# Issuing the first weight tile on ScalarE's DMA queue instead of SyncE's, in a four-layer gated attention kernel

## The chip, the cores and the metric

The kernel runs on the 8 cores of one Trainium2 chip. Each core computes 2 of the 16 batches with its own inputs and a full copy of the weights; the cores don't talk to each other. The metric is the device time of the slowest core in microseconds (us), median of several runs.

## The reference

Four layers, each of a cross-attention of x on a fixed context and a feed-forward part, both added to x with a gate. x and the context are 16 x 64 x 512 in float32.

```
x = x + tanh(g_xattn[0]) * L0_xattn(layernorm(x), ctx)   # 32 heads of 128, 4 KV heads, keys from [ctx, latents]
x = x + tanh(g_ffn[0])   * L0_ffn(layernorm(x))          # SwiGLU with dynamic int8 quantisation
x = x + tanh(g_xattn[1]) * L1_xattn(layernorm(x), ctx)   # 32 heads, 8 KV heads, RoPE, mask
x = x + tanh(g_ffn[1])   * L1_ffn(layernorm(x))          # base projection and 8 mixed LoRA experts
x = x + tanh(g_xattn[2]) * L2_xattn(layernorm(x), ctx)   # 16 heads of 96, 4 KV heads
x = x + tanh(g_ffn[2])   * L2_ffn(layernorm(x))          # base projection and top-2 LoRA experts
x = x + tanh(g_xattn[3]) * L3_xattn(layernorm(x), ctx)   # autocorrelation by Fourier transforms
x = x + tanh(g_ffn[3])   * L3_ffn(layernorm(x))          # SwiGLU, 1376 wide
```

What the change touches is the very start: LayerNorm of x, the transposes of x and of the context, and `V = [ctx, layernorm(x)] @ Wv` of layer 0, the first product.

## The kernel before

All tensors have 128 rows (partitions). A core's 2 x 64 rows of x are one tile of 128 x 512. The weights are one long array in DRAM, cut into tiles of mostly 128 x 2048 float32 (1024 KB). A tile is transferred into one of 7 buffers `raw`, and then split in two parts for precise products: ScalarE (ACT) copies it rounded to `split` (step `HI`, line 1015), VectorE (DVE) subtracts that from the tile (step `LO`, line 1209). TensorE (PE) multiplies with both parts. A step of one half of a tile is written `hi` or `lo`, of a whole tile `HI` or `LO`.

The order on every engine is fixed by a text of words that the program walks through; every engine executes its own part of each word in this order and waits on semaphores for the others. It begins:

```
START = """LN:a0 LO TURN:a0 WARM:q1:8:9 hi TURN:ctx HI LO lo SPREAD:ctx LO WARM:q1:5:103 lo hi LO WARM:q1:7:102 hi LO HI VALUES:0:0 hi
    VALUES:0:1 LO HI"""
```

`LN:a0` is the LayerNorm of x (VectorE and GpSimd), its result is `zn`. `TURN:a0` is its transpose on PE by the identity matrix `ident` (line 655) and the copy into `hid` by ScalarE and VectorE. `WARM` is filler: products of ident with itself (line 642), 8, 5 and 7 of them, each in two records. `TURN:ctx` transposes the context, `SPREAD:ctx` copies it beside the latents in `hid` (line 1041). `VALUES:0:0` and `VALUES:0:1` are the first products with weights (line 623), both with tile 0, which is Wv of layer 0. `LN`, `TURN:a0` and the fillers wait for the semaphores `loaded["x"]` and `loaded["ident"]`, `TURN:ctx` waits for `loaded["ctx"]`, the first `hi` on ScalarE for `tile_in[0]`.

Every transfer is issued by SyncE (SP), on one queue. `INPUTS` says before which weight tile each other input is issued: x and ident before tile 0, ctx and gates before tile 1, pos, rope and mask before tile 8. From tile 7 on SyncE waits before an issue until VectorE has split the tile that was in that buffer (line 552 is the issue).

Of the kernel before, what the change touches and what calls it, by code (L numbers as in the profile page):

```python
# [17 lines left out]
P = 128  # L18
# [382 lines left out]
def build(nc, dram, y):  # L401
    steps, tiles, last_use = plan()
    tile_at = {name: i for i, (name, _) in enumerate(tiles)}
    number, events = dict.fromkeys(ENGINES, 0), {}
    for step in steps:
# [11 lines left out]
    def at(who, step, event):  # L417

        if step[0] in ("HI", "LO") and (who, step, event) not in events:
            step = step[:2] + (1 if step[2] == 2 else 2,)  # L420
        return events[who, step, event]

    with ExitStack() as ctx:
        def sb(name, cols, dt=F32, stack=ctx):
            return stack.enter_context(nc.sbuf_tensor(name, [P, cols], dt))

        def sem(name):
            return ctx.enter_context(nc.semaphore(name))
# [4 lines left out]
        tile_in = [sem("tile_in%d" % i) for i in range(RAW_SLOTS)]  # L433
# [9 lines left out]
        raw = [sb("raw%d" % i, TILE) for i in range(RAW_SLOTS)]  # L443
# [78 lines left out]
        def counter(me):  # L522

            count = [0]

            def one(step, event):
                count[0] += 1
                assert events[me, step, event] == count[0], (me, step, event)
                return 1

            return one
# [3 lines left out]
        @block.sync  # L535
        def _(sp):
            waiting = list(INPUTS)
            offset = 0
            for i in range(len(tiles) + 1):
                while waiting and (waiting[0][3] <= i or i == len(tiles)):  # L540
                    name = waiting.pop(0)[0]
                    if name == "fourier":

                        sp.wait_ge(dve_done, at("dve", ("DOWN0",), "x"))
                    sp.dma_start(loads[name], dram[name]).then_inc(loaded[name], 16)
                if i == len(tiles):
                    break
                slot, cols = i % RAW_SLOTS, tiles[i][1]
                if i >= RAW_SLOTS:

                    sp.wait_ge(dve_done, at("dve", ("LO", i - RAW_SLOTS, 1), "lo"))
                sp.dma_start(raw[slot][:, 0:cols], dram["weights"][offset:offset + P * cols].rearrange("(p c) -> p c", p=P)
                             ).then_inc(tile_in[slot], 16)
                offset += P * cols
            sp.wait_ge(dve_done, at("dve", ("ADD3",), "x"))
            sp.dma_start(y, x[:, :]).then_inc(stored, 16)
            for e in ENGINES:
                sp.wait_ge(done[e], number[e])
            sp.wait_ge(stored, 16)
# [6 lines left out]
        def _(pe):  # L566
# [68 lines left out]
            def warm(step):  # L635

                _, name, n, _ = step
                if step == next(s for s in steps if s[0] == "WARM"):
                    pe.wait_ge(loaded["ident"], 16)
                bank_free(step, name)  # L640
                for i in range(n):
                    pe.matmul(bank[name][:, 0:P], ident[:, :], ident[:, :], start=True, stop=True)  # L642
# [34 lines left out]
            def keys(step):  # L677
                _, lay, h = step
                tokens(lay)
                w, w_lo = tile_hi(tiles_of(step)[0][0])  # L680
                o = "q%d" % (h % 2)
                bank_free(step, o)
                n, hd = G * HD[lay], HD[lay]
                if lay == 1:

                    three(bank[o][:, :], [[ctxTv[:, a, k, :] for a in range(2)] for k in range(KC)],
                          [[w[:, a, k * n:(k + 1) * n] for a in range(2)] for k in range(KC)], rhs_lo=w_lo).then_inc(pe_done, one(step, "made"))
                    return
                for i in range(2):
                    c = (2 * h + i) * hd  # L690
                    mm = three(bank[o][0:hd, i * 2 * P:(i + 1) * 2 * P], [[w[:, a, k * n + c:k * n + c + hd] for a in range(2)] for k in range(KC)],
                               [[both_of[:, a, k, :] for a in range(2)] for k in range(KC)], lhs_lo=w_lo)
                mm.then_inc(pe_done, one(step, "made"))
# [315 lines left out]

        @block.scalar  # L1010
        def _(act):
            one = counter("act")

            def copy(dst, src, step, event, **scaled):
# [756 lines left out]
```

## Time and profile before

| | us |
|---|---|
| median of 3 runs | 311.55 (311.26 to 311.59) |
| the profiled execution | 310.99 |
| its span on the slowest core, core 5 | 309.2 |
| spans of the other cores | 306.3 to 308.4 |
| PE busy | 288.4 |
| DVE busy | 245.0 |
| ACT busy | 200.0 |

The profile records one execution. All its times are from the first instruction of a core; the rows are of core 5, the slowest, if nothing else is said. A row of the timeline gives start, length, engine, line, operation, what is written and read, how often, and in brackets how long the engine stood idle before and what ended that. PEld is PE's loading of weights, SPq the issuing of transfers by SyncE. "Landing" is when a transfer's semaphore is complete.

### The profile page before, as it was taken

The numbers are of one execution on the slowest core, as the hardware profiler recorded it, in microseconds if no ns is written. First come the engines' busy times: TensorE is split into PE (matmuls) and PEld (weight loads), VectorE is DVE, ScalarE is ACT, GpSimd is POOL, SyncE is SP. The second block draws the span as 40 slices with busy tenths as digits, with TensorE's granted clock in tenths as the row PEclk, the third lists the DMA queues.
The fourth block names the chain that finished last, engine by engine and source line by source line (L and its number), as shares of the span: only waits on it lengthen the run. The fifth ranks groups of instructions, "written<-read, shape, count | busy, mean of one in ns | idle before, by whom it ended". The sixth has DMA issues, their size and how long they took to land.

```text
span 309.2 us, 4535 instructions; the slowest of 8 cores (306.3 to 309.2 us)
## 1 busy us (share of the span) xinstructions
PE 288.4 (93%) x1586; PEld 243.2 (79%) x1586; DVE 245.0 (79%) x379; ACT 200.0 (65%) x382; POOL 59.5 (19%) x50
## 2 busy tenths in 40 slices
PE   1999999999999897999999999999998887799997
PEld 2889888888887685878888888789997655488886
DVE  2476899799689897999979598567377788798992
ACT  2577898898864754679876885134698951565650
POOL 0000023121432222258233400000023101100000
PEclk9999999999999997999999999799999999999999
DMA  5999999999999485689945959533653688302000
GB/s 169 320 322 337 331 335 336 331 338 342 306 328 301 140 260 184 219 259 272 309 141 220 290 141 298 206 122 138 191 169 137 213 252 268 136 2 102 0 3 34
DMA packets 11111, 68.04 MB, mean 220 GB/s; under 512 B 1360, under 2 KB 1744, under 8 KB 4048
## 3 DMA queue, kind: packets, MB, share of 16 engines
q1 hardware_dynamic: 11088, 67.74, 67.4%
q8 instruction: 13, 0.21, 0.3%
q14 instruction: 10, 0.08, 0.1%
HBM read 67.47 MB, written 0.26 MB: 219 GB/s over the span
## 4 chain that ended last, share of the span: by engine, by line
PE 77%; DVE 10%; ACT 4%; DMA 3%; issue 3%; POOL 2%; SPq 0%; POOLq 0%; ACTq 0%; DVEq 0%
PE bank_q L623 21%; PE bank_o L623 21%; PE bank_s L759 5%; PE bank_q L605 5%; PE bank_s L623 5%; PE bank_v L780 5%; DVE split L1209 3%; DMA ctx_sb<-in_ctx 3%; PE bank_t L738 3%; PE bank_p L768 3%; ACT split L1015 2%; PE bank_v L642 1%; POOL prob L1590 1%; DVE x_sb L1203 1%; ACT prob L1086 1%
## 5 line engine op out<-in xcount | busy, mean ns | idle before, releaser
L1209 DVE TENSOR_TENSOR split<-raw,split 128x1024 fp32r<-128x1024 f32 (+4 forms) x94 | 147.7, 1589 | 9.5 <-ACT split L1015 9.4
L1015 ACT ACTIVATE split<-raw 128x1024 fp32r<-128x1024 f32 (+5 forms) x99 | 121.0, 1250 | 14.2 <-DMA raw<-in_weights 6.9
L623 PE MATMUL bank_o<-split,OT 128*128 128x512 f32 (+1 forms) x240 | 60.7, 404 | 0.0
L623 PE MATMUL bank_q<-split,hid 128*128 128x512 f32 (+1 forms) x240 | 58.7, 393 | 0.0
L623 PEld LDWEIGHTS bank_o<-split,OT 128*128 128x128 f32 (+1 forms) x240 | 44.2, 189 | 9.8 <-DVE OT L1341 0.2
L623 PEld LDWEIGHTS bank_q<-split,hid 128*128 128x128 f32 x240 | 43.7, 188 | 8.2
L1590 POOL TENSOR_TENSOR prob<-prob,sinv 128x512 f32<-128x512 f32 (+1 forms) x20 | 25.4, 1270 | 111.0 <-DVE sinv L1334 111.0
L1086 ACT ACTIVATE prob<-bank_s,bias 128x128 f32<-128x128 f32 (+1 forms) x80 | 26.6, 347 | 9.3 <-DVE bias L1325 9.3
L1574 POOL TENSOR_TENSOR qn<-rotary 128x512 f32<-128x512 f32 x9 | 17.9, 1994 | 29.5 <-DVE rotary L1288 29.5
L780 PE MATMUL bank_v<-PT,V 128*128 128x256 f32 (+1 forms) x80 | 20.8, 382 | 0.8 <-ACT PT L1015 0.8
L759 PE MATMUL bank_s<-KT,QT 128*128 128x128 f32 (+2 forms) x160 | 20.6, 272 | 0.0
L759 PEld LDWEIGHTS bank_s<-KT,QT 128*128 128x128 f32 (+1 forms) x160 | 19.8, 191 | 0.7 <-issue 0.3
L605 PE MATMUL bank_q<-split,hid 128*128 128x512 f32 (+2 forms) x72 | 18.1, 402 | 2.2 <-DVE hid L1249 1.2
L605 PEld LDWEIGHTS bank_q<-split,hid 128*128 128x128 f32 x72 | 13.5, 204 | 6.1 <-ACT hid L1015 2.3
L1325 DVE TENSOR_REDUCE bias<-bank_s 128x4 f32<-128x512 f32 (+1 forms) x20 | 11.6, 578 | 7.9 <-PE bank_s L759 7.9
L1341 DVE TENSOR_TENSOR OT<-bank_v,OT 128x512 fp32r<-128x512 f32 (+1 forms) x20 | 13.7, 683 | 5.0 <-ACT OT L1015 4.8
L780 PEld LDWEIGHTS bank_v<-PT,V 128*128 128x128 f32 (+1 forms) x80 | 14.0, 184 | 3.3 <-ACT PT L1015 1.0
L1086 ACT ACTIVATION_READ_ACCUMULATOR prob<-bank_s,bias 128x1 f32 x80 | 16.5, 206 | 0.0
L1628 POOL TENSOR_TENSOR ln<-ln,lnp 128x1 f32<-128x1 f32 x8 | 4.4, 554 | 61.2 <-DVE ln L1229 61.2
L1015 ACT ACTIVATE OT<-bank_v 128x512 fp32r<-128x512 f32 (+1 forms) x20 | 12.0, 600 | 5.2 <-PE bank_v L780 5.2
L623 PE MATMUL bank_s<-split,hid 128*128 128x512 f32 (+2 forms) x72 | 15.1, 360 | 0.0
L1015 ACT ACTIVATE PT<-bank_p 128x512 f32<-128x512 f32 x20 | 12.1, 605 | 2.4 <-PE bank_p L768 2.3
(230 smaller groups left out, 381.7 us busy)
## 6 DMA issues: line engine op xcount, KB each, us to landing
raw<-in_weights SPq DMA_DIRECT2D x54, 1024.0 KB, 8.7
raw<-in_weights SPq DMA_DIRECT2D x7, 768.0 KB, 6.4
inv<-in_ffn SPq DMA_DIRECT2D x1, 1152.0 KB, 23.5
four<-in_fourier SPq DMA_DIRECT2D x1, 832.0 KB, 9.3
rope_sb<-in_rope SPq DMA_DIRECT2D x1, 512.0 KB, 19.6
raw<-in_weights SPq DMA_DIRECT2D x1, 512.0 KB, 11.6
raw<-in_weights SPq DMA_DIRECT2D x1, 384.0 KB, 9.2
route_sb<-in_route SPq DMA_DIRECT2D x1, 324.0 KB, 7.8
```

Of the source, the lines that this page charges most:

```text
L605: mm = pe.matmul(out, rows[k][a], columns[k][b], start=a == b == k == 0, stop=a == 1 and k == n - 1)
L623: mm = pe.matmul(out, lhs[i][a], rhs[i][b], start=first and i == a == b == 0, stop=last and i == len(lhs) - 1 and (a, b) == passes[2][:2])
L738: mm = pe.transpose(bank["t"][0:hd, c * P:(c + 1) * P], qn[g % 2][:, c * hd:(c + 1) * hd], ident[:, :])
L759: mm = pe.matmul(bank[o][:, t * n:(t + 1) * n], QT[g % 2][0:hd, t * P:(t + 1) * P], KT[0:hd, k0:k0 + n], start=lay != 1, stop=lay != 1 or ...
L780: mm = pe.matmul(bank["v"][0:hd, b * n:(b + 1) * n], V[:, v0:v0 + hd], PT[:, b * n:(b + 1) * n], start=True, stop=True)
L1015: act.activation(dst, src, ACT.Copy, **scaled).then_inc(act_done, one(step, event))
L1086: ins = act.activation(dst, bank["s%d" % (g % 2)][:, t * n:(t + 1) * n], ACT.Exp, bias=bias[:, c:c + 1], scale=-1.0, accum_out=ssum[:, c:c ...
L1209: dve.tensor_tensor(w[:, 1, half(i, h)], raw[i % RAW_SLOTS][:, half(i, h)], f(w[:, 0, half(i, h)]), ALU.subtract).then_inc(dve_done, one(s ...
L1325: dve.tensor_reduce(bias[:, c:c + G], bank["s%d" % (g % 2)][:, 0:G * n].rearrange("p (t k) -> p t k", t=G), AX_X, ALU.min).then_inc(dve_do ...
L1341: dve.tensor_tensor(lo, bank["v"][0:hd, :].rearrange("p (b g q) -> p b g q", b=BC, g=G), f(hi), ALU.subtract).then_inc(dve_done, one(step, ...
L1574: pool.tensor_tensor(dst[:, :], turned[0][:, :], turned[1][:, :], ALU.add).then_inc(pool_done, one(step, "out"))
L1590: pool.tensor_tensor(pr, pr, inv, ALU.mult).then_inc(pool_done, one(step, "p"))
```

## The change

The transfer of weight tile 0 is no longer issued by SyncE between ident and ctx, but by ScalarE as its first instruction. Buffer, size, source and semaphore stay the same.

```diff
@@ -546,6 +546,9 @@
                 slot, cols = i % RAW_SLOTS, tiles[i][1]
+                if i == 0:
+                    offset += P * cols
+                    continue
                 if i >= RAW_SLOTS:
@@ -1009,6 +1012,9 @@
         @block.scalar
         def _(act):
+            cols = tiles[0][1]
+            act.dma_start(raw[0][:, 0:cols], dram["weights"][0:P * cols].rearrange("(p c) -> p c", p=P)).then_inc(tile_in[0], 16)
+
```

The queue of SyncE at the start of the program, before; `raw` are the buffers of the weight tiles:

```order
L545 DMA x_sb<-in_x 128x512
L545 DMA ident_sb<-in_ident 128x128
L552 DMA raw<-in_weights 128x2048
L545 DMA ctx_sb<-in_ctx 128x512
L545 DMA gates_sb<-in_gates 128x16
L552 DMA raw<-in_weights 128x2048 x7
```

and after:

```order
L545 DMA x_sb<-in_x 128x512
L545 DMA ident_sb<-in_ident 128x128
L545 DMA ctx_sb<-in_ctx 128x512
L545 DMA gates_sb<-in_gates 128x16
L555 DMA raw<-in_weights 128x2048 x7
```

ctx and all later transfers moved up by one place. ScalarE's instructions at the start, before:

```order
L1010 UNCONDITIONAL_BRANCH
L1015 ACT_TABLE_LOAD
L1015 ACTIVATE hid<-bank_t 128x2x128
L1015 ACTIVATE hid<-bank_p 128x2x128
L1015 ACTIVATE split<-raw 128x1024
```

and after:

```order
L1013 UNCONDITIONAL_BRANCH
L1016 DMA raw<-in_weights 128x2048
L1021 ACT_TABLE_LOAD
L1021 ACTIVATE hid<-bank_t 128x2x128
L1021 ACTIVATE hid<-bank_p 128x2x128
L1021 ACTIVATE split<-raw 128x1024
```

The issue stands ahead of the load of the function table; the rest keeps its order.

## Rows read from the trace of the kernel before

**Rows 1.** The page: busy time by engine, and the chain's share by engine

```profile
PE 288.4 (93%) x1586; PEld 243.2 (79%) x1586; DVE 245.0 (79%) x379; ACT 200.0 (65%) x382; POOL 59.5 (19%) x50
...
PE 77%; DVE 10%; ACT 4%; DMA 3%; issue 3%; POOL 2%; SPq 0%; POOLq 0%; ACTq 0%; DVEq 0%
```

**Rows 2.** The chain in order of time, 0 to 50 us: start, length, what

```profile
1.63 0.42 SPq L552
...
2.09 8.76 DMA ctx_sb<-in_ctx
...
11.55 2.68 PE bank_q L642 x24
14.23 5.61 PE bank_s L623 x24
```

**Rows 3.** Timeline of core 5, 0 to 16 us

```profile
0.72 1.28 ACT L1015 ACT_TABLE_LOAD   x1 [0.72 <-PEq L1765]
...
3.73 0.69 DVE L1226 BATCH_NORM_STATS2 ln<-x_sb 128x6 f32<-128x512 f32 x1 [2.88 <-DMA x_sb<-in_x]
...
6.19 0.66 PE L655 MATMUL bank_t<-ident_sb,zn 128*128 128x128 f32 x2 [6.19 <-DVE zn L1233]
...
6.89 0.38 ACT L1015 ACTIVATE hid<-bank_t 128x256 fp32r<-128x256 f32 x1 [4.88 <-PE bank_t L655]
7.07 3.42 PE L642 MATMUL bank_q<-ident_sb 128*128 128x128 f32 x16
...
10.21 1.06 ACT L1015 ACTIVATE split<-raw 128x1024 fp32r<-128x1024 f32 x1 [2.52 <-DMA raw<-in_weights]
...
10.90 0.44 PE L655 MATMUL bank_t<-ident_sb,ctx_sb 128*128 128x128 f32 x2 [0.41 <-DMA ctx_sb<-in_ctx]
...
12.87 1.06 ACT L1041 ACTIVATE hid<-ctxT 128x1024 fp32r<-128x1024 f32 x1
```

**Rows 4.** Waits of PE, 0 to 100 us: total, times, longest

```profile
PE bank_t L655 <- DVE zn L1233: 6.2, 1, 6.2
PE bank_t L655 <- DMA ctx_sb<-in_ctx: 0.4, 1, 0.4
```

**Rows 5.** The timeline's transposes of ctx on core 2, then core 4

```profile
11.00 0.44 PE L655 MATMUL bank_t<-ident_sb,ctx_sb 128*128 128x128 f32 x2 [0.70 <-DMA ctx_sb<-in_ctx]
...
11.12 0.69 PE L655 MATMUL bank_t<-ident_sb,ctx_sb 128*128 128x128 f32 x2
```

**Rows 6.** DMA issues: queue, count, KB each, us from issue to landing

```profile
x_sb<-in_x SPq DMA_DIRECT2D x1, 256.0 KB, 3.0
ctx_sb<-in_ctx SPq DMA_DIRECT2D x1, 256.0 KB, 8.8
...
ident_sb<-in_ident SPq DMA_DIRECT2D x1, 64.0 KB, 2.7
```

**Rows 7.** Windows: from:to, length, PE, PEld, DVE, ACT, POOL, PEclk, DMA share, GB/s

```profile
0.00:2.00 2.00, 0.00 (x0) 0.00 (x0) 0.06 (x1) 1.28 (x1) 0.19 (x4) 1.00 0.03 7
2.00:3.00 1.00, 0.00 (x0) 0.00 (x0) 0.00 (x0) 0.00 (x1) 0.00 (x0) 1.00 0.90 277
3.00:5.00 2.00, 0.00 (x0) 0.00 (x0) 1.03 (x3) 0.00 (x0) 0.09 (x1) 1.00 0.79 198
5.00:6.00 1.00, 0.00 (x0) 0.00 (x0) 0.50 (x1) 0.00 (x0) 0.46 (x1) 1.00 0.44 127
6.00:8.00 2.00, 1.81 (x9) 1.84 (x10) 0.66 (x3) 0.77 (x2) 0.00 (x0) 1.00 0.89 274
13.00:14.00 1.00, 1.00 (x13) 1.00 (x11) 0.99 (x1) 0.92 (x1) 0.00 (x0) 1.00 1.09 344
```

**Rows 8.** DMA queue in 1.6:2.6 (x), then 3.3:5: packets, MB, share of 16 engines

```profile
q1 hardware_dynamic: 76, 0.16, 56.3%
...
q1 hardware_dynamic: 42, 0.34, 82.9%
```

**Rows 9.** What SyncE's queue waited for, whole span

```profile
SPq L552 <- DVE split L1209: 210.4, 50, 16.7
```

## The prediction

> **What bounds the kernel now.** I read the page first. TensorE (PE) is busy 93% of a span of 309.2 us, and the chain of work that ended last is 77% PE [rows 1]. So what decides is when PE may begin and whether it then runs without gaps. From the chain in order of time, the start of the program [rows 2]: the chain follows SyncE's issues, then the landing of ctx (2.09 to 10.85 us), the transposes of ctx, 24 filler matmul records, and from 14.23 us the first product with weights. The reader is to see there that ctx ends the wait, and not the first weight tile. From the timeline of the same stretch [rows 3]: x has landed at 3.73 us, LayerNorm takes from there to 6.19 us, PE transposes, runs 16 filler records to 10.49 us, and waits 0.41 us for ctx. So two things reach the same point nearly together: ctx at 10.85 us, and a chain that begins with the landing of x and is done at 10.49 us. From the waits of PE between 0 and 100 us [rows 4]: 6.2 us for the normalised x, 0.4 us for ctx, nothing else. A later start is therefore nowhere swallowed by a wait in this stretch; it goes on to the end.
>
> **The budget at the start.** PE's first transpose needs zn (x landed, plus 6.19 - 3.73 = 2.46 us) and the identity matrix, ident. From the start of the first transpose to the end of the 16 fillers it is 10.49 - 6.19 = 4.30 us. This chain has 10.90 - 10.49 = 0.41 us to spare on the core profiled. On core 2 it has 0.7 us, and on core 4 PE's wait for ctx isn't listed at all [rows 5]. What comes earlier than this gives at most 0.41 us; what makes x or ident later than this costs all of it.
>
> **Part 1: the issue leaves SyncE's queue.** One issue of weights is taken out between ident and ctx: ctx and all behind it are issued 2.09 - 1.63 = 0.46 us earlier. The gates, the other weight tiles and all other loads stand behind it on that queue. From tile 7 on SyncE waits for free buffers, 210.4 us in total [rows 9], so nothing is gained there. Landing, not issue, is what takes the time: ctx is issued at 2.09 us and needs 8.8 us [rows 6].
>
> **Part 2: the issue appears on ScalarE's queue, as the first thing.** The tile's issue costs 0.42 us on SyncE (1.63 to 2.05 us in the chain [rows 2]); I take the same on ScalarE. It moves the load of ScalarE's function table (1.28 us from 0.72 us) to about 1.15 to 2.4 us. ScalarE's first real work is at 6.89 us [rows 3], so this is hidden behind the wait for x and costs nothing, with 4.5 us of cover.
>
> **Part 3: what the first tile does for those who wait for it.** ScalarE waits for it 2.52 us and takes it up at 10.21 us [rows 3]; behind this stand the copies of ctx, which need PE's transposes at 10.90 us anyway. The first product needs the spread copy, which follows at 12.87 us. With the tile at 6 us instead of 10, ScalarE's 1.06 us copy would be done before PE has turned ctx, and PE's fillers would still end 0.41 us earlier at best. So the most that the tile's early landing brings is the 0.41 us above, if ctx lands early too.
>
> **Part 4: what the first tile does to x and ident.** This is the term that decides. Before, the order on one queue was x (256 KB), ident (64 KB), the tile (1024 KB), ctx (256 KB). x took 3.0 us from issue to landing and ident 2.7 us [rows 6], with nothing beside them. Now a megabyte is issued in the same moment as x, and ident is issued 0.4 us behind both. The trace of before has one queue only, and so doesn't show how two share; I bound it from both sides.
>
> The DMA's rate in the first microseconds [rows 7]: summed over the windows (length times GB/s), 0.29 MB by 3.0 us, 0.69 by 5, 0.81 by 6, 1.36 by 8. In the window before 2 us the DMA is 3% busy, so x's first rows move from about 1.9 us. x and ident are 0.33 MB, with the tile 1.38 MB, which is reached at 8.05 us. x's 0.26 MB are moved by 2.9 us and landed at 3.7 us, 0.8 us later; the tile landed at 10.2 us, 2.15 us behind its bytes. The DMA isn't fast here: 44% busy between 5 and 6 us. So the tile takes long wherever it stands, and whoever is behind it waits long.
>
> - Lower bound, the queues are served in the order of issue: x first, then the tile, then ident. x isn't later. ident lands with 1.38 MB, at 8.05 + 0.8 = 8.85 us, against the 6.19 us at which PE needs it: 2.7 us later, less 0.41 us of slack gives +2.3 us. With the lag of the tile, 2.15 us, it is +3.6 us.
> - Upper bound, packet by packet in turn. In the window of x alone 76 packets took 56.3% of 16 engines for 1 us, 0.12 us each; in the window of the tile 42 packets took 82.9% of 16 engines for 1.7 us, 0.54 us each [rows 8]. Both have 128 rows. In turns x's last row is through after 128 x (0.12 + 0.54) / 16 = 5.3 us, from 1.9 us that is 7.2 us, landed at 8.0 us. PE starts at 8.0 + 2.46 = 10.5 us: 4.3 us later, less 0.41: +3.9 us. With a lag of 2.15 us in place of 0.8 it is +5.2 us.
>
> A value below nothing is excluded but for the 0.41 us of slack, since no byte in front of x is taken away. I take the middle of the two first values, (2.3 + 3.9) / 2 = +3.1 us, since x is issued in the same moment as the tile and has small rows: a part of it will be through before the tile's rows come. ctx then is no wait: PE reaches it at 10.49 + 3.5 = 14.0 us, and ctx has no more bytes ahead of it than before, when it landed at 10.85 us.
>
> The Trainium skill, "DMA: Bandwidth & Descriptors", section "Issuing engines are not separate DMA queues", says that transfers started by different engines run on the same 16 DMA engines and interleave, and that issuing from several engines saves only the sequencer's time. That speaks against this change: by it the gain is the 0.46 us of issue at most, and the interleaving is the upper bound above. No trace here has two load queues at once, so it isn't shown yet.
>
> **What a later start does after that.** ScalarE's and VectorE's work on the weights comes behind the spread copy in their order, so they start later too, while tiles 1 to 6 land as before. From 11 to 100 us PE has no wait [rows 4], and SyncE waits for free buffers and not the other way [rows 9]; the DMA has room later in the program. I see no place where the delay would be caught up: its share that arrives is 1. There is no new late comer: 3.1 us go to the end.
>
> **Sum.** 309.2 + 3.1 = 312.3 us of span. The profiled execution took 310.99 us, 1.8 us around its span, and lies 0.56 us under the median of 311.55. On the median: 311.55 + 3.05 = **314.6 us**.
>
> **The rivals.**
> - **x waits for the whole tile.** If turns are by row and the tile's slow rows lag as before, or ScalarE's issue gets in first, x lands with the tile's last bytes: 7.9 + 0.8 = 8.7 to 10 us. Then PE starts at 11.1 to 12.5 us, and the time is +4.5 to +5.9 us: 316.0 to 317.4 us. For it: rows of the tile take 4.5 times those of x. Against it: x is issued first or at once.
> - **Nothing moves (also: the change doesn't do what it says).** ScalarE's issue reaches the DMA engines only after x and ident, from 1 us later on. Then the tile stands where it stood, third. PE's start is unchanged, and the time is 311.1 to 311.6 us. For it: x's rows are all moved by 2.9 us, so a delay of 1.2 us is enough. Against it: ScalarE's first instruction starts at 0.72 us [rows 3], and SyncE's first issue, two places of 0.46 us ahead of 1.63 us [rows 2], at about 0.7 us.
> - **Faster.** The second queue fills the time in which the DMA idles (44% busy from 5 to 6 us), x is not touched, ctx lands early. Then the wait of 0.41 us goes and no more, as PE's fillers are the next to be late: 311.1 us on the profiled core. Over 0.62 us needs x itself to be earlier, or a core with more slack to be the slowest: 310.6 us. Little speaks for it.
> - **Slower by little.** Sharing, but at the full rate of later windows (344 GB/s [rows 7]): 1.38 MB need 4.0 us from 1.9 us, so x and ident land at 6.7 us at the latest. If x comes that late, PE starts at 9.2 us: +3.0 - 0.41 = +2.6 us. If only ident does, it is 0.5 us behind its need: +0.1 us. The middle is +1.3 us: 312.9 us.
>
> **How the numbers follow.** Forecast with its bounds (+2.3 to +3.9 us, 313.8 to 315.5): 0.42. x with the whole tile: 0.17. Slower by little (under +2.3 us): 0.18. Nothing moves: 0.16. Faster by over 0.2%: 0.07. 0.2%, 0.62 us, is about what a measurement of this kernel can tell from no change. Slower by over 0.2%: 0.42 + 0.17 + 0.17 = 0.76; within 0.2%: 0.17; faster: 0.07. The range holds 8 in 10: from 311.0 us, which takes in the case that nothing moves, to 316.9 us, most of the case of the whole tile.
>
> **What would show each step.** In the profile after: the landing of x, about 7 us instead of 3.73 (VectorE's first statistics); ident's, 9 instead of 3.9; PE's first transpose at about 9.6 instead of 6.19 us; no wait of PE for ctx; ScalarE's copy of the tile no longer waiting for DMA behind PE; the first product at about 17 instead of 14.0 us; PE without waits from there to 100 us. The forecast is wrong if x lands before 4.5 us and ident before 6 us. If they land late and the time doesn't follow, then the step that nothing is caught up has failed.

## The result and the profile after

| kernel | slowest core, median | ratio to before, 95% interval |
|---|---|---|
| before | 311.38 us (310.98 to 311.59) | |
| after | 313.69 us (312.67 to 314.23) | 1.0073 (1.0056 to 1.0089) |

The change costs 2.3 us (1.7 to 2.8 by the interval). The forecast was 314.6 us, slower with 0.76, and the range 311.0 to 316.9 us holds the time. The profile shows that two of its terms were off, and that their errors have opposite signs.

The page of the kernel after, to be set beside [rows 1]:

```profile
span 311.9 us, 4535 instructions; the slowest of 8 cores (309.0 to 311.9 us)
...
PE 287.0 (92%) x1586; PEld 242.8 (78%) x1586; DVE 245.8 (79%) x379; ACT 199.8 (64%) x382; POOL 58.9 (19%) x50
...
q1 hardware_dynamic: 10944, 66.69, 65.1%
q10 hardware_dynamic: 144, 1.05, 1.4%
...
PE 75%; DVE 13%; ACT 4%; POOL 3%; DMA 3%; issue 2%; POOLq 0%; ACTq 0%; DVEq 0%
```

The span of the slowest core is 2.7 us longer (311.9 against 309.2 us). A second load queue, q10, has appeared, with 1.05 MB: that is tile 0. So the change does what it says, and the rival that it doesn't falls. Who now heads the start is told by the chain in order of time (start, length, what), beside [rows 2]:

```profile
0.73 8.05 DMA x_sb<-in_x
...
16.55 2.68 PE bank_q L645 x24
19.23 5.61 PE bank_s L626 x24
```

ctx is gone from the chain, x has taken its place, with 8.05 us. What stood at 14.23 us now stands at 19.23 us. The timeline of core 5 (columns as in [rows 3]):

```profile
0.72 0.41 ACTq L1016 DMA_DIRECT2D raw<-in_weights  x1
0.73 0.38 SPq L545 DMA_DIRECT2D x_sb<-in_x  x1
...
1.16 1.28 ACT L1021 ACT_TABLE_LOAD   x1 [1.16 <-PEq L1771]
8.80 0.69 DVE L1232 BATCH_NORM_STATS2 ln<-x_sb 128x6 f32<-128x512 f32 x1 [7.95 <-DMA x_sb<-in_x]
...
11.26 0.66 PE L658 MATMUL bank_t<-ident_sb,zn 128*128 128x128 f32 x2 [11.26 <-DVE zn L1239]
...
12.66 1.05 ACT L1021 ACTIVATE split<-raw 128x1024 fp32r<-128x1024 f32 x1
...
15.55 0.63 PE L658 MATMUL bank_t<-ident_sb,ctx_sb 128*128 128x128 f32 x2
```

Both queues issue in the same moment, 0.72 and 0.73 us, and the load of the function table moves by 0.44 us as forecast. But VectorE's first statistics wait for x until 8.80 us instead of 3.73 us [rows 3], and everything on PE comes 5.07 us later. ScalarE's copy of the tile, and PE's transposes of ctx, no longer wait for a transfer (no bracket in their rows). PE's waits between 0 and 100 us are down to one, against two in [rows 4]:

```profile
PE bank_t L658 <- DVE zn L1239: 11.3, 1, 11.3
```

The issues of transfers (queue, count, KB each, us from issue to landing), beside [rows 6]:

```profile
raw<-in_weights ACTq DMA_DIRECT2D x1, 1024.0 KB, 8.6
...
x_sb<-in_x SPq DMA_DIRECT2D x1, 256.0 KB, 8.1
ctx_sb<-in_ctx SPq DMA_DIRECT2D x1, 256.0 KB, 8.8
...
ident_sb<-in_ident SPq DMA_DIRECT2D x1, 64.0 KB, 8.7
```

x needs 8.1 us instead of 3.0, ident 8.7 instead of 2.7; the tile lands at about 9.3 us, 0.9 us earlier than the 10.2 us of before. Why x is late is in the packets. The DMA queues of core 5 from 1.8 to 2.8 us, then from 3.8 to 4.8, then from 4.8 to 5.8 us (packets, MB, share of 16 engines; a packet of data is a row of a transfer), and below them the windows of the first 8 us (columns as in [rows 7]):

```profile
q10 hardware_dynamic: 12, 0.10, 57.0%
q1 hardware_dynamic: 26, 0.05, 42.8%
...
q10 hardware_dynamic: 28, 0.23, 78.0%
q1 hardware_dynamic: 25, 0.05, 17.0%
...
q10 hardware_dynamic: 24, 0.20, 125.8%
q1 hardware_dynamic: 24, 0.05, 31.9%
```

```profile
2.00:3.00 1.00, 0.00 (x0) 0.00 (x0) 0.00 (x0) 0.44 (x1) 0.00 (x0) 1.00 0.92 150
3.00:5.00 2.00, 0.00 (x0) 0.00 (x0) 0.00 (x0) 0.00 (x0) 0.00 (x0) 1.00 0.89 262
5.00:6.00 1.00, 0.00 (x0) 0.00 (x0) 0.00 (x0) 0.00 (x0) 0.00 (x0) 1.00 1.37 195
6.00:8.00 2.00, 0.00 (x0) 0.00 (x0) 0.00 (x0) 0.00 (x0) 0.00 (x0) 1.00 0.76 196
```

At first x gets ahead: 26 rows of x (2 KB each) for 12 rows of the tile (8 KB each), and 25 for 18 in the microsecond behind. From then on they advance nearly row for row, 25 for 28 and 24 for 24. x and the tile have 128 rows each, so x is through only when the tile nearly is: its last row starts at 7.60 us, when 107 of the tile's rows have started (107 to 123 on the eight cores). Before, x's rows moved at 76 in a microsecond [rows 8]. On core 5 the second queue brings no more bytes either: 150 GB/s instead of 277 from 2 to 3 us, and by 8 us about 1.26 MB (0.15 + 0.52 + 0.20 + 0.39) against 1.36 MB before. Over the eight cores it is about as much as before, 1.45 against 1.39 MB in the mean, and x is late on each of them (7.7 to 9.1 us). The Trainium skill, "DMA: Bandwidth & Descriptors", section "Issuing engines are not separate DMA queues", has it that such transfers share the same 16 engines and interleave and that a second issuing engine saves sequencer time only. The trace agrees with both halves, and adds the price.

**All cores.** The table has the means over the 8 cores of one profiled execution each, in us from a core's first instruction. "First product" is marked by PE's record 44, counted from 0, a filler that starts 0.4 us (four records) ahead of the first product itself in both kernels and in all others here but e5, e6 and e7; "rest" is from there to the start of the last matmul; a half-clock stretch is one of 3.4 us in which PE is granted 0.50 of its clock.

| profiled kernel | x landed | PE's first transpose | first product | last matmul | rest | half-clock stretches, all cores |
|---|---|---|---|---|---|---|
| before | 3.86 | 6.33 | 13.83 | 305.80 | 291.97 | 9 |
| after | 8.41 | 10.89 | 18.17 | 308.88 | 290.71 | 4 |

The start is 4.3 us later in the mean, the end only 3.1 us. So 1.3 us are made up behind the first product, where the prediction saw no place for it. The experiments go after both: what makes x late, and what gives a part back. In most executions of e1, e2 and e6, in some of e7 and in all of e4 some cores were granted a lower clock over tens of microseconds; for times only the other executions are used below (for e4 the other six cores), and the landings of e1 are from an execution in which this began at 25 us, behind them.

### The profile page after: what moved, and what is told of

The parts are those of the page before. It is cut to its first block, busy times and chain, and to the rows that moved or that the text cites. A ratio compares the mean times of both kernels' runs of the same rounds, so it can differ in the third digit from the quotient of the medians.

```text
span 311.9 us, 4535 instructions; the slowest of 8 cores (309.0 to 311.9 us)
## 1 busy us (share of the span) xinstructions
PE 287.0 (92%) x1586; PEld 242.8 (78%) x1586; DVE 245.8 (79%) x379; ACT 199.8 (64%) x382; POOL 58.9 (19%) x50
## 3 DMA queue, kind: packets, MB, share of 16 engines
q10 hardware_dynamic: 144, 1.05, 1.4%
## 4 chain that ended last, share of the span: by engine, by line
PE 75%; DVE 13%; ACT 4%; POOL 3%; DMA 3%; issue 2%; POOLq 0%; ACTq 0%; DVEq 0%
PE bank_q L626 21%; PE bank_o L626 19%; PE bank_s L762 5%; DVE split L1215 5%; PE bank_s L626 5%; PE bank_q L608 5%; PE bank_v L783 4%; DMA x_sb<-in_x 3%; PE bank_t L741 3%; PE bank_p L771 2%; PE bank_q L645 2%; ACT split L1021 1%; PE bank_v L645 1%; POOL prob L1596 1%; DVE x_sb L1209 1%
## 5 line engine op out<-in xcount | busy, mean ns | idle before, releaser
L626 PEld LDWEIGHTS bank_q<-split,hid 128*128 128x128 f32 x240 | 43.7, 188 | 8.1
L608 PE MATMUL bank_q<-split,hid 128*128 128x512 f32 (+2 forms) x72 | 16.5, 376 | 2.2 <-DVE hid L1255 1.2
L608 PEld LDWEIGHTS bank_q<-split,hid 128*128 128x128 f32 x72 | 12.4, 188 | 5.7 <-ACT hid L1021 2.3
L658 PE MATMUL bank_t<-ident_sb,zn 128*128 128x128 f32 x12 | 2.7, 313 | 14.1 <-DVE zn L1239 11.3
```

The lines of the kernel that those rows point to most:

```text
L608: mm = pe.matmul(out, rows[k][a], columns[k][b], start=a == b == k == 0, stop=a == 1 and k == n - 1)
L626: mm = pe.matmul(out, lhs[i][a], rhs[i][b], start=first and i == a == b == 0, stop=last and i == len(lhs) - 1 and (a, b) == passes[2][:2])
```

## The experiments

Times of whole kernels are medians of the slowest core, ratios are to the kernel before run beside them.

### What makes x late

**e1: the tile first, on the one queue.** From the kernel before; tile 0 goes ahead of x, all on SyncE.

```diff
+            sp.dma_start(raw[0][:, 0:tiles[0][1]], dram["weights"][0:P * tiles[0][1]].rearrange("(p c) -> p c", p=P)
+                         ).then_inc(tile_in[0], 16)
...
+                if i == 0:
+                    offset += P * cols
+                    continue
```

> One queue again, SyncE's, but in the order tile 0, x, ident, ctx. Theory A (two queues take turns row by row, so the last row of x goes with the last row of the tile): standing behind the tile costs about what standing beside it costs. x, issued 0.45 us later than in the changed kernel, lands at 8.7 to 9.3 us (8.80 in the changed kernel), PE's first transpose at 11.2 to 11.8 us, the time as the changed kernel, 313.2 to 314.3 us. Theory B (the harm is in the use of a second queue, which slows both): x lands when 1.3 MB are moved without it, at 7 us or before, and the time is under 313 us.

Measured: x landed at 7.56 us in the mean of the cores (6.7 to 8.55), which is 0.85 us earlier than in the changed kernel, where it is issued beside the tile and not behind it. The one execution that can be used took 312.84 us. Both theories missed: A wanted x at 8.7 to 9.3 us, B at 7 us or before. What the landing shows is that taking turns with the tile was no better for x than to stand behind the whole of it.

**e2: the same bytes in rows half as long.** From the kernel after; tile 0 comes in two transfers of 128 rows of 4 KB (its semaphore then counts 16 more, in the waits too).

```diff
-            act.dma_start(raw[0][:, 0:cols], dram["weights"][0:P * cols].rearrange("(p c) -> p c", p=P)).then_inc(tile_in[0], 16)
+            first = dram["weights"][0:P * cols].rearrange("(p c) -> p c", p=P)
+            for half_0 in (slice(0, cols // 2), slice(cols // 2, cols)):
+                act.dma_start(raw[0][:, half_0], first[:, half_0]).then_inc(tile_in[0], 16)
```

> The changed kernel, but ScalarE issues tile 0 as two transfers of half the columns, so its rows are 4 KB and the first 128 rows are only 512 KB. Theory A (turns row by row): x's 128 rows go with the 128 rows of the first half, 128 x (0.12 + 0.27) / 16 = 3.1 us from 1.9 us, landed at 5.8 us, with the larger lag of the changed kernel up to 6.6 us; ident's 128 rows go with the second half and land at 8.5 to 9.5 us, and then ident, not x, sets PE's start, at 8.6 to 9.6 us. Time 312.3 to 313.5 us. Theory C (what is issued first on either queue goes whole before x): x as in the changed kernel, 8.8 us, and PE starts at 11.2 us.

Measured: x landed at 7.94 us (7.3 to 8.4), against 8.41 with rows of 8 KB; the one execution that can be used took 312.6 us. The queues of core 5 from 4.8 to 5.8 us:

```profile
q10 hardware_dynamic: 23, 0.09, 61.5%
q1 hardware_dynamic: 26, 0.05, 41.7%
```

Again nearly row for row, 23 to 26, and hardly more rows in that microsecond than with rows twice as long (24 to 24); from 1.8 to 6.8 us it is 100 rows of the tile and 119 of the other queue, against 94 and 114. The expectation that x would be at 5.8 to 6.6 us because the bytes of a turn halve has failed. It is nearly the count of turns alone, not their bytes, that x pays for in these first microseconds. How a row comes to cost nearly the same at 4 and at 8 KB isn't settled by this.

**e3: only x on ScalarE's queue.** From the kernel before; SyncE issues ident, tile 0, ctx.

```diff
+                    if name == "x":
+                        continue
...
+            act.dma_start(loads["x"], dram["x"]).then_inc(loaded["x"], 16)
```

> The kernel before, but x alone is issued on ScalarE's queue; SyncE issues ident, tile 0, ctx in the old order, each 0.46 us earlier. Theory A: x has 8 small rows for each DMA engine and a head start on the tile, whose issue is at 1.17 us instead of 0.72 us; x lands at 3.6 to 4.5 us, PE starts at 6.1 to 7.0 us, the time is that of the kernel before within 0.3 us, 311.1 to 311.8 us. Theory B (a second queue slows both): x lands over 5 us and the time is over 312 us.

Measured: 310.62 us (310.23 to 310.92), ratio 0.9991 (0.9978 to 1.0004). Core 5:

```profile
0.72 0.41 ACTq L1014 DMA_DIRECT2D x_sb<-in_x  x1
...
3.99 0.70 DVE L1229 BATCH_NORM_STATS2 ln<-x_sb 128x6 f32<-128x512 f32 x1 [3.14 <-DMA x_sb<-in_x]
...
8.83 1.06 ACT L1018 ACTIVATE split<-raw 128x1024 fp32r<-128x1024 f32 x1 [0.87 <-DMA raw<-in_weights]
```

A second queue does no harm in itself. Here the tile is issued 0.45 us behind x and not in the same moment, and x landed at 4.14 us in the mean, 0.3 us later than before; on core 5 the tile is there 1.4 us earlier. The first product comes 0.2 us earlier in the mean.

**e4: x on time, LayerNorm late.** From the kernel before; VectorE waits for tile 0 before LayerNorm. This makes the delay without touching a transfer.

```diff
                     dve.wait_ge(loaded["x"], 16)
+                    dve.wait_ge(tile_in[0], 16)
```

> The kernel before with all transfers as they were; only VectorE's LayerNorm waits for tile 0 (10.2 us) besides x (3.7 us). It measures what a late start of PE alone costs at the end, without a change to the transfers. LayerNorm starts at 10.2 us, PE's first transpose at 12.7 us instead of 6.2, the first product at 20.1 us instead of 14.0: +6.1 us. Theory D (the share that arrives is 1): +6.1 us, 317.5 us. Theory E (some of it is caught up in the stage from 90 to 105 us, where GpSimd and VectorE and not PE set the pace, and fewer stretches at half clock follow): +3.5 to +5 us, 314.9 to 316.4 us.

Measured on six cores: the first product 5.6 us later (5.1 to 6.5), the last matmul 4.7 us later (3.1 to 6.7), as theory E had it. So a late start alone, without a second queue, arrives at the end for the most part, and here too about 0.9 us of it are made up.

**e5: the tile on ScalarE's queue, but after x and ident.** From the kernel after.

```diff
+            act.wait_ge(loaded["x"], 16)
+            act.wait_ge(loaded["ident"], 16)
             act.dma_start(raw[0][:, 0:cols], dram["weights"][0:P * cols].rearrange("(p c) -> p c", p=P)).then_inc(tile_in[0], 16)
```

> The changed kernel, but ScalarE waits for x and ident to land before it issues tile 0. Theory A (the harm is the turns that x and ident share with the tile's rows): x lands at 3.5 to 4.2 us as in the kernel before, PE's first transpose is back at 6.0 to 6.7 us. The tile is now issued at about 4 us and shares its turns with tile 1, so it lands at 12 to 13.5 us; the first product comes 3.8 us behind it (10.2 to 14.0 us in the kernel before), at 15.8 to 17.3 us. Time 312 to 313.2 us, between the two kernels. Theory B (a second queue at the start slows all transfers): x over 5 us.

Measured: 320.0 us (319.58 to 320.74), ratio 1.0268 (1.0232 to 1.0305). Half of the expectation held: x landed at 3.68 us and PE started at 6.16 us in the mean. But the tile did not land at 12 to 13.5 us. Core 5, and below it the tile's transfer:

```profile
4.37 0.38 ACTq L1018 DMA_DIRECT2D raw<-in_weights  x1
...
18.55 1.06 ACT L1023 ACTIVATE split<-raw 128x1024 fp32r<-128x1024 f32 x1 [10.47 <-DMA raw<-in_weights]
...
22.10 4.21 PE L626 MATMUL bank_s<-split,hid 128*128 128x512 f32 x9 [7.96 <-ACT hid L1049]
```

```profile
raw<-in_weights ACTq DMA_DIRECT2D x1, 1024.0 KB, 14.2
```

With ctx and the first of tiles 1 to 6 already on the other queue, and the rest of them issued beside it, the tile needs 14.2 us, and all of PE's work waits for it. On top of the idle time the clock falls. Windows of core 7, the slowest there (from:to, length, PE, PEclk, DMA share, GB/s):

```profile
14.10:16.00 1.90, 0.00 (x0) 1.00 0.94 336
16.00:22.00 6.00, 0.00 (x0) 0.53 0.96 315
22.00:28.00 6.00, 5.39 (x15) 0.61 1.01 351
```

PE has had nothing to do since about 14 us; from 16 us on the granted clock is near its lower level (1.2 GHz), and part of the first products runs at it. So neither of the two places tried for the tile on ScalarE's queue is good: it is either beside x or beside six other tiles.

### What a start that is not late would bring

**e6: ctx ahead of tile 0**, so that PE's wait of 0.41 us for ctx goes (kernel before, one number in `INPUTS`).

```diff
-INPUTS = [("x", D, F32, 0), ("ident", P, F32, 0), ("ctx", D, F32, 1), ("gates", 16, F32, 1), ("pos", P, I32, 8),
+INPUTS = [("x", D, F32, 0), ("ident", P, F32, 0), ("ctx", D, F32, 0), ("gates", 16, F32, 1), ("pos", P, I32, 8),
```

> The kernel before, one queue, with ctx and the gates issued third and fourth and tile 0 fifth. It tests the budget at the start: ctx no longer ends PE's wait (0.4 us), but the tile lands 0.3 MB later, at about 10.9 us, and ScalarE's copies of ctx stand behind its copy of the tile. First product at 14.0 to 14.8 us (13.8 us mean over the cores in the kernel before). Time 311.0 to 311.9 us, no change that can be told. If the 0.41 us of PE's wait were all that counts, it would be 310.6 to 311.0 us.

Measured: 311.34 and 311.63 us, no gain, as expected. PE's fillers are done earlier (record 44 by 0.7 us in the mean), but they then wait for ScalarE's copies, and the first product itself is where it was, at 14.18 us in the mean of the cores against 14.20. The last matmul is even 0.96 us later: the profile has 12 half-clock stretches instead of 9, and in 7 of 8 cores (before: 4) a stretch near 90 us that takes 11.9 us instead of 11.1. This pointed to the place that the later experiments take apart.

**e7: the same, and the words of `START` reordered for an early ctx.**

```diff
-START = """LN:a0 LO TURN:a0 WARM:q1:8:9 hi TURN:ctx HI LO lo SPREAD:ctx LO WARM:q1:5:103 lo hi LO WARM:q1:7:102 hi LO HI VALUES:0:0 hi
-    VALUES:0:1 LO HI"""
+START = """LN:a0 TURN:a0 WARM:q1:2:9 TURN:ctx SPREAD:ctx WARM:q1:10:103 hi lo hi lo VALUES:0:0 hi hi LO HI
+    VALUES:0:1 hi LO HI"""
```

> As the run before, and in addition the order of the work follows the landings: PE transposes ctx right behind x, ScalarE copies and spreads ctx ahead of tile 0, 12 fillers in place of 20. Then the first product waits for the tile's copy alone: tile at 10.9 us, copied by 13.0 us, first product at 13.0 us instead of 13.8 to 14.2, second pass as the low parts come. The next products are bound by tiles 1 and 2, which land as before, so 0.4 to 1.0 us are left of it: 310.3 to 311.0 us if the rest of the program costs the same. Theory E (an early start runs into the collision of GpSimd and VectorE near 90 us, +1.15 us on a core, and into a stretch at half clock near 119 us, +1.7 us): 310.8 to 312 us in spite of the earlier start.

Measured: ratio 0.9998 (0.998 to 1.0016). Core 5:

```profile
12.69 5.83 PE L623 MATMUL bank_s<-split,hid 128*128 128x512 f32 x24 [1.29 <-ACT split L1015]
...
20.63 2.13 PE L605 MATMUL bank_q<-split,hid 128*128 128x512 f32 x8 [1.17 <-DVE split L1209]
22.60 2.97 PE L623 MATMUL bank_q<-split,hid 128*128 128x512 f32 x12
```

The first product begins 1.3 us earlier (12.69 instead of 13.99 us in the timelines), and the gain is gone at the next tile, whose split is late: the last row stood at 22.48 us before. So an earlier start is given back within 10 us here. On all eight cores the stretch near 90 us is the long one, 11.9 us.

### What gives a part of the delay back

Near 90 us GpSimd scales tile `down0` when it lands (lines 1598 to 1605), while VectorE splits other tiles. Core 5 of the kernel before:

```profile
88.62 3.04 POOL L1605 TENSOR_TENSOR raw<-raw,inv 128x1024 f32<-128x1024 f32 x1 [6.10 <-DMA raw<-in_weights]
...
89.93 3.88 DVE L1209 TENSOR_TENSOR split<-raw,split 128x2048 fp32r<-128x2048 f32 x1 [0.52 <-ACT split L1015]
```

and core 1 of the same execution:

```profile
89.59 2.29 DVE L1209 TENSOR_TENSOR split<-raw,split 128x2048 fp32r<-128x2048 f32 x1 [0.52 <-ACT split L1015]
...
89.81 4.36 POOL L1605 TENSOR_TENSOR raw<-raw,inv 128x1024 f32<-128x1024 f32 x1 [7.63 <-DMA raw<-in_weights]
```

Whoever starts first holds up the other. On core 5 GpSimd does, ends 1.73 us into VectorE's split (88.62 + 3.04 - 89.93), and that split takes 1.59 us more than 2.29. On core 1 VectorE does, and it is GpSimd that takes longer, 4.36 us instead of some 2.4. The Trainium skill, "SBUF — State Buffer", section "Who interferes with whom", states that a VectorE instruction with both inputs in SBUF contends with GpSimd's reads, and that the one issued first gets the shared pair of ports while the other is held up. The trace agrees in both orders. In the kernel after, core 5:

```profile
88.34 2.38 POOL L1611 TENSOR_TENSOR raw<-raw,inv 128x1024 f32<-128x1024 f32 x1 [0.95 <-DMA raw<-in_weights]
88.38 3.42 DVE L1215 TENSOR_TENSOR split<-raw,split 128x1024 fp32r<-128x1024 f32 x1 [0.47 <-ACT split L1021]
```

The tile's landing releases GpSimd 0.3 us earlier than before, while VectorE is later in its order: GpSimd now meets an earlier and smaller split (3.42 instead of 1.22 us). PE's records 500 to 560 in this place take 11.9 us on the four cores with the large collision before, and 11.1 us without; after, one core has 11.5, one 11.3, the others 11.1. That the later start is enough for this is shown by e4: nothing is left out there and no transfer moved, and these records take 11.1 us on all eight cores. In e3, with the start nearly where it was, they take 11.9 us on all eight.

The other part is the clock. Windows of PE on core 5 before:

```profile
118.00:119.40 1.40, 1.07 (x6) 0.99 0.89 363
119.40:122.80 3.40, 3.40 (x10) 0.50 0.51 202
197.90:201.30 3.40, 3.40 (x11) 0.50 0.79 308
```

PE is busy through both stretches, at half clock. In the rows of all kernels one near 119 us costs 1.5 us, one near 195 to 201 us mostly 1.2 us (up to 1.6), and not every core has them. In the profiled executions 7 cores had the second one before and 4 after, and 2 and 0 the first.

**e8: the kernel before with hardly any scaling.** GpSimd scales 8 columns of each half; the rest of the scaling of `down0` is left out.

```diff
-                pool.tensor_tensor(down, down, gain.unsqueeze(1).broadcast_to([P, I0 // P, D]), ALU.mult).then_inc(pool_done, one(step, "down"))
+                pool.tensor_tensor(down[:, :, 0:8], down[:, :, 0:8], gain[:, 0:8].unsqueeze(1).broadcast_to([P, I0 // P, 8]), ALU.mult).then_inc(pool_done, one(step, "down"))
```

> The kernel before, but GpSimd scales only 8 of the 512 columns of each half of the tile down0 (the rest of that scaling is left out), so its 2 to 3 us beside VectorE's work near 90 us are gone. Theory E (this operation, when it falls on VectorE's split of a tile, costs 0.8 us there and 0.3 us behind; 4 of 8 cores of the kernel before show it): the stretch from PE's record 500 to 560 takes 11.1 us on all cores instead of 11.1 or 11.9, and the time is 0.5 to 1.2 us lower, 309.9 to 310.6 us. Rival: the two lengths of the stretch have another cause; the cores still show both and the time stays within 0.3 us.

Measured: 309.96 us (309.0 to 312.25), ratio 0.9935 (0.9909 to 0.9962), or 1.4 us less by the medians and 2.0 by the ratio. Core 5:

```profile
89.18 0.56 POOL L1605 TENSOR_TENSOR raw<-raw,inv 128x16 f32<-128x16 f32 x1 [6.41 <-DMA raw<-in_weights]
90.17 2.29 DVE L1209 TENSOR_TENSOR split<-raw,split 128x2048 fp32r<-128x2048 f32 x1 [0.52 <-ACT split L1015]
```

VectorE's split is back at 2.29 us, and records 500 to 560 take 11.1 us on all 8 cores. So the collision is shown. Its price on a core is 0.8 us in these records and 1.2 us up to the last matmul (core 0 of the kernel before: 291.10 us of rest against 289.9, with no half-clock stretch). The time lies at the lower end of what was expected, but the gain of 1.4 to 2.0 us is more than 1.2; what the rest of it is isn't shown.

**e9: the kernel after with the same left out.**

> The changed kernel, with GpSimd scaling only 8 columns of each half of tile down0 (the rest of the scaling is left out, so the output is not the reference's). Theory (the later start moves VectorE's 2048-column split clear of GpSimd's scaling): the changed kernel has hardly any collision left, so taking the scaling away brings 0 to 0.4 us: 313.3 to 313.7 us, stretch of PE records 500 to 560 still 11.1 to 11.2 us on all cores; against the kernel before with the same cut (309.96 us) it is then +3.3 to +3.7 us, most of the start's +4.3 us. Rival (the scaling costs its 1.4 us wherever it falls, and the missing part of the delay is elsewhere): 312.3 us, 2.3 us over 309.96.

Measured: 312.62 us (312.0 to 313.52), ratio 1.0041 (1.0025 to 1.0057). Against e8 that is 1.0041 / 0.9935 = 1.0107, +3.3 us, as the theory had it, but by the medians only 2.7 us (312.62 - 309.96). Leaving the scaling out also took 1.0 us off the kernel after (1.0073 to 1.0041), where the theory wanted 0 to 0.4 and the rival 1.4. The profiled execution of the kernel after had little of the collision; its other executions may have had more of it, or of the smaller one of core 5 above, which I can't see. The time lies between the two expectations, so the theory was too strong: the change shrinks the collision's price, as the rows above show, but doesn't take it away.

**e10: the scaling behind the split.** From the kernel before, nothing left out: GpSimd waits until VectorE has split the large tile ahead.

```diff
                 pool.wait_ge(tile_in[i % RAW_SLOTS], 16 * (i // RAW_SLOTS + 1))
+                pool.wait_ge(dve_done, at("dve", ("LO", i - 3, 1), "lo"))
```

> The kernel before, with one wait more: GpSimd scales tile down0 only when VectorE has split the 2048-column tile ahead of it (about 92 us). Nothing is left out. Its next reader, ScalarE's split of down0, is at about 103 us, GpSimd's next work at 96.3 us. Collision theory: VectorE's split takes 2.29 us on all cores, stretch of PE records 500 to 560 11.1 to 11.3 us instead of 11.53 in the mean, total 310.0 to 310.8 us. Rival (the scaling slows whatever VectorE does beside it, and now falls on the rotary step, which is on the chain from 93 to 96 us): no gain, 311.2 to 311.8 us, with VectorE's rotary steps longer than 0.41 and 0.68 us.

Measured: 309.41 us (308.74 to 311.61), ratio 0.9921 (0.989 to 0.9952). Core 5:

```profile
90.05 2.29 DVE L1209 TENSOR_TENSOR split<-raw,split 128x2048 fp32r<-128x2048 f32 x1 [0.52 <-ACT split L1015]
...
92.52 2.41 POOL L1606 TENSOR_TENSOR raw<-raw,inv 128x1024 f32<-128x1024 f32 x1 [9.88 <-DVE split L1209]
...
93.92 0.41 DVE L1287 TENSOR_TENSOR rotary<-bank_q,cossin 128x256 f32<-128x256 f32 x1
```

Both run at their own speed, and records 500 to 560 take 11.1 us on all eight cores. The rotary steps of VectorE, which have one input in PSUM, take 0.41 us beside the scaling as they do without it; the rival falls. The gain of 1.9 us by the medians is more than expected (310.0 to 310.8 us), and more than the 1.2 us that the collision costs a core.

**e11: e3 and e10 together.**

> Both parts that did no harm: only x on ScalarE's queue (310.62 us alone), and the scaling behind VectorE's split. Collision theory: e3 had the collision on 7 of 8 cores, so here it is worth more than in the kernel before: 1.0 us off, 309.3 to 310.0 us, with 11.1 to 11.3 us for PE records 500 to 560 instead of 11.94. Rival (scaling slows the rotary step as much): 310.4 to 310.9 us.

Measured: 308.52 us (308.46 to 308.81), ratio 0.9913 (0.9889 to 0.9936). This beats both kernels, 2.8 us under the one before. Whether x on ScalarE's queue adds anything to e10 isn't shown: the intervals of the two ratios nearly coincide.

**e12: the change on top of e10.**

> The changed kernel, with the scaling of down0 behind VectorE's split: the change on top of a base that has no collision (309.41 us; mean span over cores and executions 306.6 us). Nothing is left out. Every core then takes 289.9 us from the first product to the last matmul, plus 1.2 to 1.6 us for each stretch at half the granted clock; that has held with and without the change, so the part of the start's delay that arrives is 1 but for these stretches. Two theories of the part that is missing. A (the profiled start, +4.0 to +4.3 us, is that of all executions, and fewer half-clock stretches give about 0.9 us back in the mean): mean span 309.8 to 310.3 us, slowest core 312.8 to 313.6 us. B (the start varies between executions, the profiled one was a late one, and the half-clock stretches give only some 0.2 us back, 5.4 to 5.8 of them an execution instead of 6.9 to 7.7): mean span 309.3 to 309.8 us, slowest core 312.0 to 312.8 us, and the first product of this profile up to 1 us earlier than the 18.2 us of the two profiles so far.

Measured: 313.02 us (312.62 to 313.66), ratio 1.0059 (1.0038 to 1.008). On a base without the collision the change costs 3.6 us by the medians (313.02 - 309.41) and 4.3 by the ratios (1.0059 / 0.9921), not 2.3. The mean span of all cores, 309.94 us, and the slowest core lie in the ranges of A. But of A's 0.9 us from fewer half-clock stretches only a part is there: 5.8 stretches an execution instead of the 6.5 of e10, as B had it, and this profile's first product is 0.4 us earlier than in the two before. Neither theory holds whole.

**The account.** The spans of all cores in all the executions used are known too, profiled or not, and so is the mean granted clock of each, 0.005 to 0.006 lower for each half-clock stretch. From these:

| kernel | executions | mean span of all cores | half-clock stretches an execution |
|---|---|---|---|
| before | 52 | 307.75 | 7.2 |
| after | 6 | 310.45 | 6.0 |
| e8, without the scaling | 8 | 306.77 | 7.5 |
| e9, e8 with the change | 10 | 309.62 | 5.2 |
| e10, scaling behind the split | 6 | 306.60 | 6.5 |
| e12, e10 with the change | 5 | 309.94 | 5.8 |

With the scaling where it was, the change adds 2.7 us to the mean span; without the collision 2.85 us (e9 to e8) and 3.34 us (e12 to e10), 3.1 in the mean. So the collision hides about 0.4 us of the delay; this is no more than the two pairs differ from each other, so its size is uncertain. There are 0.7 to 2.3 fewer half-clock stretches an execution, each 1.2 to 1.5 us on one core of eight: about 0.2 us. Together 0.6 us. In the profiled executions of the three kernels with the change and their three bases the first product stands 4.0 us later (18.17, 18.19, 17.76 against 13.83, 14.19, 14.17 us). 4.0 less 0.6 is 3.4, of which 2.7 is measured. The last 0.7 us stay open; the start of an execution that wasn't profiled isn't known.

What is sure is the rest of the program. With neither a collision nor a half-clock stretch, it is the same in every kernel of this table, from the first product to the last matmul: 289.97 us on core 1 and 289.94 us on core 7 after, 289.9 us on core 1 of e10, 289.87 and 289.86 us on cores 1 and 4 of e9, 289.92 us on core 0 of e12. No microsecond of the delay is caught up by the work itself. And in the two profiled executions the 1.3 us come out whole. Before, nine half-clock stretches make up 1.5 us in the mean of the cores and the collision on four cores 0.6 us; after, four stretches make up 0.6 us and what is left of the collision 0.2 us. That gives back 0.9 and 0.4 us. So the larger part there is the half-clock stretches, and no run shows that the change is the cause of their being fewer.

## Where the prediction was right, and where it missed

- **What bounds the kernel, and the budget at the start: right.** ctx left the chain, x took its place, 2.46 us of LayerNorm follow, the slack of 0.41 us went (PE's wait for ctx is gone), and PE has no other wait up to 100 us.
- **Parts 1 to 3: right.** Issue times moved by the 0.46 and 0.44 us said; ScalarE's table load is hidden; the tile's earlier landing brings nothing, as PE's fillers are later anyway.
- **Part 4, the size of the start: mis-sized.** "I take the middle of the two first values, (2.3 + 3.9) / 2 = +3.1 us, since x is issued in the same moment as the tile and has small rows: a part of it will be through before the tile's rows come." That part is small: in the first two microseconds x moves 51 rows for 30 of the tile's, then row for row. Its upper bound was the mechanism: turns row for row. It landed x at 8.0 us; measured are 8.8 us on core 5 and 8.41 us in the mean, since x's last row starts at 7.60 us on core 5 and the landing follows 1.2 us behind it, not 0.8. The first product is +5.0 us there and +4.3 us in the mean. The bound with the tile's own lag, 5.2 us, would have been the term for core 5. The sequence "x, then the tile, then ident" of the lower bound is not what happens: ident was not the last to be waited for.
- **"Its share that arrives is 1": failed, by a little.** The work catches up nothing, in that the step holds. But a later start changes what VectorE is doing when GpSimd's scaling starts, and goes with fewer half-clock stretches. Of 4.0 us some 2.7 arrive in the mean span, 2.3 in the slowest core. Waits of PE, to which the prediction looked, show neither: in both places PE is busy, or waits for a VectorE instruction that is longer than its kind.
- **The sum is close because of two misses, and that is luck.** 3.1 us times 1 was forecast. It is about 4.0 us in the start, and about 0.7 of it (as a share) arrives.
- **The rivals.** "x waits for the whole tile" is nearly what the landing shows, by its sub-case of turns by row; its price at the end (+4.5 us and more) didn't come for the reason above. "Nothing moves" and "slower by little" (x at 6.7 us at the latest) fall by x's landing, 7.7 us or later on every core. "Faster" falls too: the second queue didn't fill the idle time without touching x, and the two queues together moved 1.45 MB in the first 8 us instead of 1.39.

## What to carry to other kernels

A large transfer that was moved to a second queue beside a small urgent one took about every other turn: in such a case count rows, not bytes, and expect the small one to land with the large one. Moving the small one instead did no harm here. A delay or gain at the start arrives whole only as far as the engines that work beside each other later don't meet in another phase; look for instructions that take longer than others of their shape, and fix their order with a wait, which here was worth more (2 us) than all that was tried at the start.

## What was not expected of the hardware

- Two load queues with work, after a head start of the one with small rows (26 for 12), advanced nearly one row each, 24 for 24 and 25 for 28, with rows of 2 KB beside 8 KB; and rows of 4 KB passed no faster than rows of 8 KB in these first microseconds (23 against 24 in one of them).
- x behind the whole tile on one queue lands earlier (7.56 us) than beside it on two (8.41 us).
- A tile issued alone on the second queue, behind ctx and beside six tiles of the other queue, took 14.2 us to land. Those six took 18.6 us in the median, so it shared their crowd; over the whole of the same kernel the median is 7.3 us.
- GpSimd's scaling and VectorE's split of float32 tiles in SBUF hold each other up for almost the whole of their overlap: 3.88 us instead of 2.29, 3.42 instead of 1.22, and 4.36 instead of 2.4 us for GpSimd when it starts second.
- PE loses 1.2 to 1.5 us in a stretch of 3.4 us at half the granted clock while it is busy, at two places of the program and not on all cores. With the change they were fewer in each of the three pairs (5.2 to 6.0 an execution against 6.5 to 7.5), but e11, whose start is not late, has only 5.2, and no edit here moved them alone. So the start isn't shown to be their cause.
